# Tiles below the diagonal in columns 0 to 2 multiplied into PSUM banks of their own and summed in SBUF; row sums on VectorE

### Which function is being tuned?

```
def _L0_gnn_ref(x, adj, W1, b1, W2, b2):
    h = x @ W1.T + b1
    h = h @ W2.T + b2
    A = adj + jnp.eye(adj.shape[0], dtype=adj.dtype)
    rowsum = A.sum(axis=1)
    r_inv_sqrt = jnp.power(rowsum, -0.5)
    A = r_inv_sqrt[:, None] * A * r_inv_sqrt[None, :]
    return A @ h

def _L1_gnn_ref(x, adj, W, b):
    rowsum = adj.sum(axis=1)
    d_inv_sqrt = jnp.where(rowsum > 0, rowsum ** (-0.5), 0.0)
    normalized_adj = d_inv_sqrt[:, None] * adj * d_inv_sqrt[None, :]
    return jax.nn.relu((normalized_adj @ x) @ W + b)

h = jnp.maximum(_layernorm(x, axis=-1), 0.0)
x = x + _L0_gnn_ref(h, adj, W1, b1, W2, b2)     # x 4096 x 256, adj 4096 x 4096, HID 128
h = jnp.maximum(_layernorm(x, axis=-1), 0.0)
x = x + _L1_gnn_ref(h, adj, W, b)
```

### What does the change do?

The six "ones" products are gone: VectorE adds those tiles too. Tiles left of the diagonal in columns 0, 1 and 2 are multiplied by a new step "erow", each in banks 4 and 5 with its own start and stop. "ecopy" on ScalarE copies the first of a row (column 0) to acc, and "eadd" on VectorE adds the next ones; "row" is left for columns 3 and up, and "radd" on VectorE adds its banks to acc. degA takes the count in column COL_ONE from acc and from PSUM together. The loads read tiles of column 0 of far rows early, and there are 77 loads of tiles where there were 80. The kind "warm" is in the code but in no list.

```diff
 PE_ORDER = """
-ones 0 4, turn 0, hidden 0, turn 1, ones 1 5, hidden 1, ones 0 2, turn 2, hidden 2, turn 3, ones 0 1, deg 0
-hidden 3, ones 1 3, turn 4, ones 1 2, hidden 4, row 1 0, col 0 0, deg 1, turn 5, hidden 5, row 2 0, turn 6
-col 0 1, hidden 6, row 3 0, turn 7, row 2 1, hidden 7, deg 2, row 3 1, col 2 2, row 4 0, col 0 2, col 1 2
...
+turn 0, hidden 0, turn 1, hidden 1, turn 2, hidden 2, turn 3, hidden 3, turn 4, hidden 4, deg 0, turn 5
+hidden 5, col 0 0, erow 1 0, turn 6, erow 3 0, erow 7 0, erow 4 0, erow 6 0, hidden 6, deg 1, erow 2 0
+col 0 1, col 1 1, turn 7, erow 5 0, erow 2 1, hidden 7, erow 3 1, deg 2, erow 6 1, erow 5 1, erow 3 2, col 0 2
...
 DVE_ORDER = """
...
+sum 0 7, mean 0, mean 1, mean 2, sum 0 4, sum 0 1, sum 0 5, sum 0 0, mean 3, sum 0 3, mean 4, sum 0 2, mean 5
+sum 0 6, fold 0, degA 0, d0 0, sum 1 1, mean 6, scaleU 0, add 0 0, d1 0, sum 1 5, sum 1 6, sum 1 3, sum 1 4
+sum 1 2, sum 1 7, fold 1, sum 2 2, degA 1, d0 1, scaleU 1, mean 7, add 0 1, sum 2 6, add 1 1, sum 2 7, sum 2 3
...
 LOAD_ORDER = """
...
+x 0, weights, t 0 7 17, x 1, t 0 4 16, t 0 3 15, x 2, t 0 6 14, t 0 1 13, x 3, t 0 5 12, t 0 0 11, t 0 2 10
+x 4, t 3 0 9, t 1 6 8, x 5, t 7 0 7, t 1 3 6, t 1 1 5, t 6 0 4, x 6, t 1 0 3, t 1 5 2, t 1 4 1, t 4 0 0
+t 1 2 17, t 1 7 11, x 7, t 2 2 3, t 2 0 9, t 2 6 7, t 2 3 0, t 5 0 11, t 2 7 4, t 2 1 9, t 2 4 13, t 3 1 5
...
+                if kind == "eadd":
+                    r, c = step[1:]
...
+                    for half in range(2):
+                        dve.wait_ge(unit_ps, unit_of["erow", r, c] + half + 1)
...
+                        nc.vector.tensor_tensor(acc[:, at], acc[:, at],
+                                                ps[:, 4 + half, 0:2 * UW].rearrange("p (b n) -> p b n", b=2), ALU.add
+                                                ).then_inc(eadd_ok, 1)
+                if kind == "ecopy":
+                    r, c = step[1:]
+                    for half in range(2):
+                        act.wait_ge(unit_ps, unit_of["erow", r, c] + half + 1)
+                        at = slice(QB * r + 2 * half, QB * r + 2 * half + 2)
+                        nc.scalar.activation(acc[:, at], ps[:, 4 + half, 0:2 * UW].rearrange("p (b n) -> p b n", b=2),
+                                             ACT.Copy).then_inc(ecopy_ok, 1)
+                if kind == "erow":
+                    r, c = step[1:]
+                    wait_loaded(pe, first_stay(r, c))
+                    pe.wait_ge(U_ok, c + 1)
+                    for half in range(2):
+                        wait_bank(step, half)
+                        multiply(slot(first_stay(r, c)[0]), half, 4 + half, lambda j: U[:, QB * c + j], slice(0, UW), True,
+                                 closes=True)
```

More of the change, by code:

```diff
@@ L30 @@
 BANK_H = 6
+WARM_BANK = 3
 BANK_T = 6
@@ L45 @@
 PE_ORDER = """
-ones 0 4, turn 0, hidden 0, turn 1, ones 1 5, hidden 1, ones 0 2, turn 2, hidden 2, turn 3, ones 0 1, deg 0
-hidden 3, ones 1 3, turn 4, ones 1 2, hidden 4, row 1 0, col 0 0, deg 1, turn 5, hidden 5, row 2 0, turn 6
-col 0 1, hidden 6, row 3 0, turn 7, row 2 1, hidden 7, deg 2, row 3 1, col 2 2, row 4 0, col 0 2, col 1 2
-row 3 2, row 4 2, deg 3, row 4 1, col 2 3, row 5 1, row 4 3, col 1 3, row 5 2, col 0 3, row 5 3, deg 4
-row 5 0, col 0 4, row 5 4, col 3 4, row 6 0, deg 5, row 6 2, row 7 0, row 7 5, col 2 5, col 1 5, row 6 4
@@ new lines @@
+hidden 5, col 0 0, erow 1 0, turn 6, erow 3 0, erow 7 0, erow 4 0, erow 6 0, hidden 6, deg 1, erow 2 0
+col 0 1, col 1 1, turn 7, erow 5 0, erow 2 1, hidden 7, erow 3 1, deg 2, erow 6 1, erow 5 1, erow 3 2, col 0 2
+col 1 2, col 2 2, erow 5 2, erow 7 1, erow 4 1, deg 3, erow 6 2, erow 4 2, col 0 3, col 3 3, col 2 3, row 4 3
+col 1 3, deg 4, row 5 3, col 1 4, col 3 4, col 0 4, row 5 4, col 2 4, deg 5, row 6 3, row 6 4, col 0 5
+col 3 5, row 6 5, col 1 5, deg 6, row 7 3, col 4 5, col 1 6, col 6 6, row 7 4, bprep, col 3 6, row 7 5
@@ L56 @@
+row 7 6, col 0 6, col 5 6, col 2 6, erow 7 2, deg 7, col 5 5, col 4 4, col 2 5, late 0, col 4 6, turn0 0
+late 2, proj 0, turn0 2, late 3, proj 2, turn0 3, late 4, proj 3, turn0 4, late 6, proj 4, turn0 6, late 1
+own 0, proj 6, turn0 1, late 5, proj 1, late 7, turn0 5, own 2, proj 5, own 3, turn0 7, own 4, proj 7, own 6
+own 1, own 5, own 7
 """
 DVE_ORDER = """
-mean 0, mean 1, mean 2, sum 0 0, mean 3, sum 0 5, sum 0 3, sum 0 6, sum 0 7, mean 4, fold 0, mean 5, degA 0
-d0 0, sum 1 1, d1 0, scaleU 0, sum 1 4, sum 1 6, sum 1 7, fold 1, degA 1, d0 1, mean 6, sum 2 5, add 0 0
@@ new lines @@
+sum 0 6, fold 0, degA 0, d0 0, sum 1 1, mean 6, scaleU 0, add 0 0, d1 0, sum 1 5, sum 1 6, sum 1 3, sum 1 4
+sum 1 2, sum 1 7, fold 1, sum 2 2, degA 1, d0 1, scaleU 1, mean 7, add 0 1, sum 2 6, add 1 1, sum 2 7, sum 2 3
+sum 2 4, eadd 2 1, sum 2 5, fold 2, d1 1, eadd 3 1, degA 2, eadd 6 1, d0 2, scaleU 2, eadd 5 1, d1 2, sum 3 3
+eadd 3 2, add 0 2, sum 3 4, add 1 2, sum 3 7, add 2 2, sum 3 5, eadd 5 2, sum 3 6, eadd 7 1, fold 3, eadd 4 1
+degA 3, eadd 6 2, d0 3, scaleU 3, eadd 4 2, d1 3, sum 4 6, add 0 3, add 3 3, sum 4 7, add 2 3, sum 4 5
@@ new lines @@
+sum 4 4, fold 4, degA 4, add 1 3, d0 4, scaleU 4, sum 5 7, radd 4, add 1 4, add 3 4, sum 5 6, d1 4, add 0 4
+sum 5 5, fold 5, add 2 4, sum 6 7, degA 5, d0 5, scaleU 5, add 0 5, radd 5, sum 6 6, d1 5, fold 6, add 3 5
+degA 6, add 1 5, d0 6, scaleU 6, radd 6, add 4 5, add 1 6, add 6 6, add 3 6, sum 7 7, add 0 6, add 5 6
+add 2 6, fold 7, eadd 7 2, d1 6, add 5 5, degA 7, add 4 4, d0 7, scaleU 7, add 2 5, badd, radd 7, lateadd 0
+olov 0 0, add 4 6, lateadd 2, x1 0, d1 7, stats2 0, lateadd 3, x1 2, lateadd 4, stats2 2, x1 3, lateadd 6
@@ L70 @@
+stats2 3, ylow 0, x1 4, lateadd 1, stats2 4, ylow 2, x1 6, ylow 3, olov 3 0, lateadd 5, stats2 6, x1 1
+lateadd 7, stats2 1, ylow 4, x1 5, olov 4 0, stats2 5, olov 4 1, ylow 6, olov 6 1, olov 6 0, ylow 1, x1 7
+stats2 7, olov 5 0, olov 1 1, ylow 5, olov 5 1, ylow 7, olov 7 1
 """
 ACT_ORDER = """
-relu0 0, turned0 0, relu0 1, sq 0, ucopy 0, relu0 2, sq 1, turned0 1, ucopy 1, relu0 3, turned0 2, sq 2
-ucopy 2, sq 3, turned0 3, relu0 4, ucopy 3, turned0 4, relu0 5, sq 4, acc 0, ucopy 4, turned0 5, relu0 6
@@ L74 @@
[L74 to L78, removed]
+relu0 0, turned0 0, sq 0, relu0 1, ucopy 0, turned0 1, sq 1, ucopy 1, relu0 2, turned0 2, sq 2, relu0 3
@@ new lines @@
+ucopy 2, turned0 3, relu0 4, ucopy 3, turned0 4, sq 3, ucopy 4, relu0 5, turned0 5, ucopy 5, relu0 6, sq 4
+ecopy 1 0, ecopy 3 0, turned0 6, ecopy 7 0, ecopy 4 0, ecopy 6 0, ecopy 2 0, relu0 7, sq 5, ucopy 6, turned0 7
+ecopy 5 0, ucopy 7, sq 6, ohi 0 0, ohi 0 1, ohi 2 0, sq 7, ohi 2 1, b2a 0, turned 0, b2a 2, turned 2, turned 3
+b2a 3, relu 0, turned 4, b2a 4, yhi 0, relu 2, turned 6, yhi 2, b2a 6, ohi 3 0, relu 3, yhi 3, turned 1
+ohi 3 1, b2a 1, relu 4, b2a 5, turned 5, yhi 4, relu 6, ohi 4 0, yhi 6, ohi 4 1, b2a 7, ohi 6 0, relu 1
@@ L79 @@
+ohi 6 1, yhi 1, ohi 1 0, turned 7, ohi 1 1, ohi 5 0, relu 5, ohi 5 1, yhi 5, ohi 7 0, relu 7, yhi 7, ohi 7 1
 """
 POOL_ORDER = """
[L81 to L84, removed]
@@ L85 @@
-norm2 5, olo 6 1, norm2 7, olo 5 1, olo 7 1
+norm 0, norm 1, pow0 0, loop 0, b1b, pow1 0, norm 2, pow0 1, pow1 1, loop 1, norm 3, norm 4, pow0 2, pow1 2
+loop 2, norm 5, pow0 3, loop 3, pow1 3, pow0 4, pow1 4, loop 4, pow0 5, norm 6, pow1 5, pow0 6, loop 5, loop 6
+olo 2 1, pow1 6, olo 2 0, norm 7, olo 0 1, pow0 7, ds 0, loop 7, pow1 7, b2 0, ds 2, b2 2, ds 3, norm2 0, b2 3
+ds 4, norm2 2, b2 4, ds 6, norm2 3, b2 6, ds 1, norm2 4, b2 1, ds 5, olo 3 1, norm2 6, b2 5, ds 7, norm2 1
+b2 7, norm2 5, olo 1 0, norm2 7, olo 7 0
@@ L86 @@
 """
 LOAD_ORDER = """
[L89 to L93, removed]
@@ L94 @@
-t 6 5 7, t 6 4 4, t 6 1 10, t 6 7 8, t 6 6 14, t 6 3 4, t 7 1 8, t 7 3 7, t 2 7 10, t 1 6 4, t 7 4 16, t 7 2 7
-t 7 7 1, t 7 6 6, t 3 6 11, t 3 7 1, t 7 6 0, more, t 6 7 7, t 1 1 14, t 2 4 16, t 7 4 6, xa 0, xa 2, t 2 6 4
-t 5 7 9, xa 3, t 7 2 3, t 7 7 4, t 1 7 10, xa 4, t 7 3 5, xa 6, xa 1, t 7 5 11, xa 5, xa 7
+x 0, weights, t 0 7 17, x 1, t 0 4 16, t 0 3 15, x 2, t 0 6 14, t 0 1 13, x 3, t 0 5 12, t 0 0 11, t 0 2 10
+x 4, t 3 0 9, t 1 6 8, x 5, t 7 0 7, t 1 3 6, t 1 1 5, t 6 0 4, x 6, t 1 0 3, t 1 5 2, t 1 4 1, t 4 0 0
@@ new lines @@
+t 1 2 17, t 1 7 11, x 7, t 2 2 3, t 2 0 9, t 2 6 7, t 2 3 0, t 5 0 11, t 2 7 4, t 2 1 9, t 2 4 13, t 3 1 5
+t 2 5 4, t 6 1 11, t 5 1 9, t 3 2 13, t 3 3 4, t 5 2 5, t 3 4 11, t 3 7 9, t 3 5 13, t 7 1 10, t 3 6 17
+t 4 1 9, t 6 2 3, t 4 2 5, t 4 4 10, t 4 6 9, t 4 7 3, t 4 3 5, t 4 5 15, t 5 3 4, t 5 4 3, t 5 7 0, t 5 5 5
+t 2 4 6, t 5 6 4, t 6 3 0, t 6 7 1, t 1 7 11, t 6 4 16, t 7 5 3, t 6 6 6, t 6 5 1, t 7 0 0, t 7 3 16, t 2 5 12
+t 7 4 1, t 7 6 2, more, t 5 7 8, t 7 7 6, t 7 2 3, t 3 7 4, xa 0, t 2 7 7, t 0 7 5, t 4 7 10, xa 2, xa 3
@@ L97 @@
+t 6 7 12, t 7 5 5, xa 4, t 7 3 9, xa 6, xa 1, xa 5, xa 7, t 7 1 7
 """
-UNITS = ("ones", "row", "col", "late", "own")
+UNITS = ("ones", "row", "erow", "col", "late", "own")
 def steps_of(text):
@@ L134, in build_program @@
```

(92 more changed lines are left out.)

### Where does the old version spend its time?

How to read it: one execution, slowest core, us unless ns; L and a number is a source line. 1 busy time by engine, 2 the same in 40 slices (tenths; PEclk the granted TensorE clock), 3 DMA queues, 4 the chain that set the end, 5 groups by cost and what they waited for, 6 DMA issues and landing times.

```text
span 396.5 us, 7593 instructions; the slowest of 8 cores (392.4 to 396.5 us)
## 1 busy us (share of the span) xinstructions
PE 366.0 (92%) x2802; PEld 353.2 (89%) x2802; DVE 182.0 (46%) x336; ACT 105.9 (27%) x226; POOL 89.9 (23%) x98
## 2 busy tenths in 40 slices
PE   0848599999999999999999999999999999999995
PEld 0848499989999999999999999999999989988773
DVE  1111867309944722754114123122233688788644
ACT  3342541413300040000000300002032466587810
POOL 1011013112030040050300330010037484547420
PEclk9997565599999999999999999999999999999999
DMA  7899999949899999989978979899824053410001
GB/s 207 286 343 338 336 334 340 314 149 313 261 319 346 340 338 336 350 291 305 306 250 279 338 238 288 275 329 301 288 64 150 2 166 84 176 33 24 0 2 53
DMA packets 15300, 94.08 MB, mean 237 GB/s; under 512 B 1824, under 2 KB 2848, under 8 KB 5024
## 3 DMA queue, kind: packets, MB, share of 16 engines
q1 hardware_dynamic: 15264, 93.59, 71.5%
HBM read 93.06 MB, written 0.52 MB: 236 GB/s over the span
## 4 chain that ended last, share of the span: by engine, by line
PE 80%; DMA 11%; DVE 3%; ACT 3%; issue 2%; SPq 0%; DVEq 0%; ACTq 0%
PE ps L665 60%; DMA xs<-x 5%; DMA tiles<-adj 4%; PE ps L698 4%; PE ps L766 3%; PE ps L782 3%; PE ps L784 3%; PE ps L783 3%; DMA more_tiles<-adj 2%; PE ps L724 2%; PE ps L656 1%; PE ps L753 1%; DVE low L546 1%; ACT hY L578 1%; ACT turned L591 1%
## 5 line engine op out<-in xcount | busy, mean ns | idle before, releaser
L665 PE MATMUL ps<-U,tiles 128*128 128x130 f32 (+1 forms) x1696 | 194.2, 275 | 0.8 <-DMA tiles<-adj 0.8
L665 PEld LDWEIGHTS ps<-U,tiles 128*128 128x128 f32 x1696 | 191.9, 191 | 1.1 <-issue 0.9
L507 DVE TENSOR_TENSOR acc<-acc,ps 128x258 f32<-128x258 f32 x56 | 23.1, 422 | 71.0 <-PE ps L665 70.6
L384 POOL TENSOR_TENSOR power<-degree,half_neg 128x4 f32<-128x4 f32 x8 | 8.1, 1010 | 178.9 <-DVE degree L474 178.9
L600 ACT ACTIVATE acc<-ps 128x520 f32<-128x520 f32 x8 | 4.8, 599 | 149.4 <-DVE degree L474 149.4
L665 PE MATMUL ps<-U,more_tiles 128*128 128x129 f32 (+1 forms) x352 | 40.8, 274 | 0.0
L665 PEld LDWEIGHTS ps<-U,more_tiles 128*128 128x128 f32 x352 | 40.1, 191 | 0.1
L698 PE MATMUL ps<-W1s,turned 128*128 128x128 f32 x128 | 22.5, 349 | 9.9 <-ACT turned L591 9.9
L698 PEld LDWEIGHTS ps<-W1s,turned 128*128 128x128 f32 x128 | 21.2, 259 | 10.9 <-issue 10.9
L782 PE MATMUL ps<-hi,Yparts 128*128 128x512 f32 x64 | 25.6, 399 | 1.0 <-DVE low L546 1.0
L783 PE MATMUL ps<-hi,Yparts 128*128 128x512 f32 x64 | 24.9, 390 | 0.0
(11 more groups left out here) (69 smaller groups left out, 371.6 us busy)
## 6 DMA issues: line engine op xcount, KB each, us to landing
tiles<-adj SPq DMA_DIRECT2D x69, 1024.0 KB, 9.9
more_tiles<-adj SPq DMA_DIRECT2D x11, 1024.0 KB, 12.4
xs<-x SPq DMA_DIRECT2D x16, 512.0 KB, 9.3
out<-hY SPq DMA_DIRECT2D x4, 128.0 KB, 1.7
Wl1s<-Wl SPq DMA_DIRECT2D x1, 256.0 KB, 6.7
W1s<-W1t SPq DMA_DIRECT2D x1, 128.0 KB, 8.8
W2s<-W2t SPq DMA_DIRECT2D x1, 128.0 KB, 5.7
b2s<-b SPq DMA_DIRECT2D x1, 128.0 KB, 6.7
```

What stands on the lines that cost most here:

```text
L507: nc.vector.tensor_tensor(acc[:, at, 0:COL_ONE], acc[:, at, 0:COL_ONE], ps[:, 4 + half, 0:2 * UW].rearrange("p (b n) -> p b n", b=2)[:, :, ...
L665: last = nc.tensor.matmul(ps[:, bank, b * UW + cols.start:b * UW + cols.stop], tile[:, j, at:at + P], operand(j), start=opens and b == 0 a ...
```

### What were the times without the change?

| | |
|---|---|
| time, median of 3 | 398.92 us (398.89 to 400.28) |
| profiled execution, its time | 398.46 us |
| its span, slowest core (all cores) | 396.5 us (392.4 to 396.5) |
| PE busy | 366.0 us, 92% |
| DVE, ACT, POOL busy | 182.0, 105.9, 89.9 us |
| DMA, share of 16 engines, queue 1 | 71.5%, 93.59 MB |

### Did it help?

Faster: a run takes 3.2% less time than it did.

The changed kernel takes 387.25 us (median of 4 runs, 385.91 to 387.60) where the kernel before took 399.6 us beside it (398.89 to 401.03): ratio 0.968, 95% interval 0.9641 to 0.9719. The profiled execution took 385.91 us, its span is 384.4 us on the slowest core (core 5; all cores 380.3 to 384.4).

What follows compares the result with a forecast made beforehand. TensorE's late start on products with U was taken to bound the first 100 us; 13.3 us (start) plus 2.8 us (turn and hidden), less 2.5 us (clock) and 4 us (holes), net 9.6 of 398.9: 389 us, range 383 to 397.

Steps and rivals of the forecast that it cites:

- The prediction's first step: First 100 us: TensorE's "ones" and "hidden" delay products with U to 79.3 us, though U 0 is scaled at 63.5 us.
- the start moves the end nearly one for one: After the first product with U: TensorE hardly stops, so the end follows the start, 13.3 us gained, if it stays fed.
- the tiles of column 0 cover the wait for U of group 1: After U 0: ready tiles of column 0 keep TensorE busy until U 1 while VectorE adds row 1.
- the 29 us of the prediction's eight tiles: After U 0: eight ready tiles of column 0, 3.7 us each, give TensorE 29 us of work.
- The 2.8 us for one group of turn and hidden more: Ahead of the first product with U: one group more of turn and hidden is already done, 2.8 us gained.
- The terms given back: Losses set against the gains: 2.5 us for low clock at the first products, 4 us of holes.
- The 2.5 us for a low clock at the start: At the first products with U: 2.5 us given back because TensorE's clock is low when they start.
- 4 us of new holes: TensorE near U 1, U 2 and the slots that free late: 4 us of holes given back.
- a net of 9.6: Whole kernel: gains less what is given back leave 9.6 us of 398.9, so 389 us.
- The prediction's other side: Slower, chance 0.07: sums delay U 1 and U 2, slots starve TensorE 20 us between 90 and 140 us; about 403 us.

### Why was the prediction right, and where its terms were off?

The change took 12.35 us off the time (399.6 to 387.25 us, ratio 0.968). Its main cause is that TensorE begins the products with U (the scaled hidden values) 12.3 us sooner (63.6 instead of 75.9 us, medians of the eight cores), because the six "ones" products are gone, and that it then has tiles of column 0 to multiply without a break; from that start to the end the medians leave 319.1 us in both kernels. Two halves of the change are needed for it, and neither gives the gain alone: with the six sums alone moved to VectorE the start came just as early (63.0 us), but the kernel took 398.42 us (0.9967 of the kernel before); with the early reading kept and six picking products put back on TensorE it took 404.16 us (1.0118).

- The prediction's first step, that TensorE and not U of group 0 sets the start, was right. U of group 0 was forecast near 65 us, as before, and is scaled at 63.9 us (63.5 before); on the slowest core the first product was forecast at 66 us instead of 79.3 and came at 65.5. The mean that stands ahead of the last sum of row 0 waits for x 5 until 48.6 us (forecast about 50), the fold of row 0 (VectorE's last step of a row's sum) is at 52.7 us (forecast 54).
- That the start moves the end nearly one for one held for this change (12.3 us of start, 12.35 us of median span) and for the picking products put back (17.4 and 17.55 us). It is no rule for every delay: thirty needless products just ahead of the first product with U moved the start by 5.8 us and the median span by only 2.8 us (the time by some 3.5 us). The same thirty in idle time ahead of the first turn moved neither (387.10 us).
- That the tiles of column 0 cover the wait for U of group 1 was right, but with less to spare than the 29 us of the prediction's eight tiles: the order has six of them ahead of the small product "deg" that ends row 1's sum, and a seventh behind it. On the slowest core U of group 1 was ready at 95.0 us, and the first product that uses it began at 95.3. How much hangs on these tiles was seen with four of them put behind that deg: TensorE waited 10.1 us for the fold of row 1 and the kernel took 404.45 us beside 403.71 us of the kernel before. With the sums alone moved, where two tiles stood ahead of it, the wait was 8.5 us.
- The 2.8 us for one group of turn and hidden more done ahead of the start agree with the order (groups 6 and 7 are left behind it, where 5, 6 and 7 were), but did not show as a gain of their own: the terms behind the start cancelled them.
- The terms given back, 6.5 us in sum, were set too high. The 2.5 us for a low clock at the start supposed that the kernel before begins at full clock, as its slowest core did (two tiles in 7.3 us). But over the eight cores the first two tiles took 7.3 to 8.5 us before (median 8.3) and 7.3 to 9.4 us in the changed kernel (median 8.5), so hardly anything was given back there. On the slowest cores it was 1.05 us (8.4 against 7.3). Against 4 us of new holes, TensorE idled 3.9 us between 66 and 350 us, where it had idled 2.2 us between 80 and 350 us before: 1.7 us more. None of it stood at U of group 1; 1.4 us stood at the fold of row 2, 1.8 us at 275 us for an add on VectorE. The two tiles behind the fold of row 2 took 9.1 us instead of 7.3, 1.7 us for the clock that I had not counted.
- On the slowest cores the sum reads 13.8 us for the start and 2.8 us for the turn and hidden, less 1.05, 1.7 and 1.7 us: 12.15 us, close to the 12.1 us by which the spans differ (396.5 and 384.4). The time fell by 12.35 us where the prediction had a net of 9.6, inside the range of 383 to 397 us.
- The prediction's other side had two links. The first happened: with the longer row of sums, U of group 1 came 1.5 us and U of group 2 10.9 us later (2.5 and 12.6 us in the medians of the cores), though no run parts the sums from the loads there. The second, that TensorE starves by it and by slots that hold far tiles, did not: it had other tiles to multiply, came to the end of row 1's sum 3 us after VectorE had folded it (90.7 and 87.6 us), and waited 1.4 us at that of row 2. With the four products put back behind, that wait rose to 3.2 us.

The step of half speed is in the Trainium skill too: "TensorE: Matmul & The Clock Gate", section "Part 1: The HAM clock gate", says that TensorE's clock has two states, 1.2 GHz when it has been idle and 2.4 GHz when it has been busy. The trace agrees in part. The same "hidden" of 16 instructions takes 3.75 us behind a wait and 1.95 us in the full row of products. But in the kernel before TensorE was busy all the time from 60 to 80 us on the slowest core, most of it with picking products, and its granted clock was at the lower level there, 0.50 and then 0.53 (window and its length in us, busy us of TensorE, of its weight loads, of VectorE, ScalarE and GpSimd, granted clock, DMA share, GB/s):

```profile
60.00:66.00 6.00, 6.00 (x30) 6.00 (x30) 3.60 (x5) 0.60 (x1) 2.99 (x4) 0.50 1.02 347
66.00:80.00 14.00, 14.00 (x70) 14.00 (x71) 6.25 (x6) 5.63 (x16) 1.74 (x1) 0.53 0.88 304
```

In that stretch trace and page differ, and the measurement decides.

The Trainium skill, "TensorE: Matmul & The Clock Gate", section "Seeing it yourself", also says that the clock events of a trace can be unreliable. This case has an example: the granted clock of the changed kernel reads 1.00 from 20 to 60 us on core 5, where each "hidden" took 3.75 us. So the mean granted clocks (0.996 on core 5, 0.953 on core 1) are not compared here; durations of equal groups are.

What stays open: the later order of the four products lost some 14 us (the ratio went from 0.968 to 1.0028, of 400 us), of which the 10.1 us wait is the greater part; how the rest is shared between the clock and the later sums of row 2 no run parts. Nor does a run part how much of the late start before came from the number of picking products and how much from the low clock at which they ran.

### What carries over to other kernels?

Work that an engine does while it waits for data is not free if it also stands ahead of the first useful step: find the first useful instruction of the bound engine, and ask what it waited for, itself or its inputs. Making the start earlier is worth only as much as there is ready work until the next input comes, so count the tiles that may be multiplied by then and read them ahead. Compare kernels by the start of the useful work and by what follows it, each by itself; here that one subtraction (319.1 us in both) told where the gain came from, though an equal rest can hide terms that cancel.

### What did the runs show that was not expected?

- A wait can cost TensorE more than its length. Behind the 8.5 us wait for the fold of row 1, with the sums alone moved, the next steps took 1.84, 1.95, 3.75 and 4.47 us, where the same steps at full speed take 0.95, 1.04, 1.95 and 3.75 us: 4.3 us more. Even the wait of 1.4 us for the fold of row 2 in the changed kernel was followed by two tiles in 9.06 us instead of 7.3, and the granted clock of core 5 was 0.50 from 120 to 122 us and 1.00 from 124 us on. The length of the wait alone does not tell it: on core 0 a wait of 1.1 us was followed by 9.06 us, on core 3 one of 1.3 us by 7.41 us.
- The thirty needless products took 6.86 to 8.05 us on the eight cores just behind a "hidden", but 8.32 to 9.55 us at the very start of the program, where TensorE had done nothing. So the same group of products has another price in another place.
